# Two attentions on eight cores: steps that alternate between head pairs, contexts of four heads in half slots, maxima rows added by GpSimd

## The chip, the cores and the metric

One Trainium2 chip, eight cores, all running the same program. Cores share nothing; each computes a part. The metric is the device time of the slowest core, in microseconds (us). Engines are named as in the profile: PE is the matmul engine (PEld its weight loads), DVE the vector engine, ACT the scalar engine, POOL GpSimd, SP the queue that issues loads.

## The reference, cut to what matters

Eight blocks run one after the other on x, of 4 x 512 tokens of width 128, each added to x after a layer norm. Two of them are attentions, and only they are changed. The first is one self-attention over 512 tokens, with rotary positions; the second is a pyramid of four:

```python
# block 3 (16 heads of width 8)
scores = einsum('bhqd,bhkd->bhqk', q, k) / sqrt(HD); probs = softmax(scores)
ctx = einsum('bhqk,bhkd->bhqd', probs, v)
# block 5: the same over every 1st, 2nd, 4th, 8th token, each with its own weights
for lvl in range(4): outs.append(_mha(query[:, ::2 ** lvl, :], ...))
current = outs[-1]
for lvl in (2, 1, 0): current = upsample(current) @ up_w[lvl].T + up_b[lvl] + outs[lvl]
```

The others are a phase memory, feed-forward mixtures of experts, and a recurrent mixing block.

## The kernel before, in words

Each core holds one sequence of 512 tokens with the 128 features on the partitions. `attention` (L865) computes both attentions. A head is 8 wide, so the queries and keys are laid out anew: four "quads", in each of which four "groups" of 32 rows hold one head each (8 rows of it are the head's, others carry the maxima). The matmuls `picked` (L1037) make that layout, one half of the quads per `Pick`.

The work is a list of steps. A step is one quad and one tile of 128 keys against 512 queries (several of them at the smaller levels) for two of the four groups, its "pair". There are 32 steps in the first attention and 44 in the second: 2 and 2 for the levels of 64 and 128 tokens, 8 for 256, 32 for 512. Steps stand in blocks of four of one pair and then four of the other. All engines walk through slots, with `AHEAD` = 6 slots ahead of the first step. In slot s:

- PE computes the scores of step s+3 (L1095) into one of two pairs of banks (it waits for the exponential of step s+1), then peak scores, with queries and keys exchanged, of a later step (L1061), half by half. Each half waits until DVE has reduced the former content of its bank. Where a group of maxima is complete it turns them (L1077), and last it multiplies the exponentials of step s with the values (L1114), two groups in two 32-column parts of the array.
- DVE reduces the peak scores to maxima (L1318, two per step). After four steps it splits the negated maxima into a high and a low part (L1328, L1329).
- ACT takes the exponentials (L1229), copies the turned maxima into two rows of each group in the stack of queries (L1220, one copy per group of heads) so that the scores come out with the maximum taken off, and copies a complete bank of contexts (L1238, L1236).
- POOL only clears memory at the start, and in the first attention makes one low part (L1391) and adds a bias.

`Peaks` groups have four steps: their batches of peak scores must be done 6 slots ahead of their first step, they are turned in the slot after, and the group's first scores wait for the rows. The product in fp32 runs as two instructions for each matmul of the code, so that a step of 512 queries has four L1114 matmuls. The sums of a level lie in two banks (or in one, below 512), and `averaged` (L1118) brings sums and averages into the natural order of features; ACT inverts the sums by Ln and Exp (L1244, L1246), and DVE multiplies (L1335). For the last bank this is one chain over 512 columns, and in the second attention the last level's product (L1134, L1136) and the sum into X (L1377) follow it; in the first attention it is L1381.

Of the kernel before, what the change touches and what calls it, by code (L numbers as in the profile page):

```python
# [74 lines left out]
class Kernel:  # L75
# [33 lines left out]
    "scalar": ["rows_kept", "expert_rows", "squared", "weights_high", "logs", "rstd", "gate_probs", "silu", "h_hi", "sines", "sigmoids", "gelus", "part_high", "values_by_act", "values_copied", "peak_rows", "probs", "bank_kept", "level_kept", "stacked_by_act"],  # L109
    "vector": ["dve_step", "weights_high_first", "weights_low_dve", "h_lo_dve", "x_high", "retrieved", "half_retrieved", "hidden_normed", "normed", "routed", "weighted", "silu_up", "angle_reduced", "magnitude_sum", "memories", "context_centred", "rotated", "part_low", "biased", "peak_found", "peaks_split", "upsampled", "mixed", "key_clamped", "averaged", "windowed", "stacked_by_dve"],  # L110
    "gpsimd": ["pool_step", "x_low", "waved", "turned_back", "weights_low", "h_lo", "part_low_pool", "weighted_waves", "key_values", "gated", "decayed", "own_weights", "own_windows"],
# [659 lines left out]
RINGS = 4  # L771
LAG = 3
AHEAD = 6
# [59 lines left out]
class Bank:  # L833


    def __init__(self, number, level, quads):
        self.number, self.level, self.quads = number, level, quads
        self.first_step = self.last_step = None
        self.first_of_pair = {}


class Pick:


    def __init__(self, number, bundle, of, half, bank, by_act, after):
        self.number, self.bundle, self.of, self.half, self.bank, self.by_act, self.after = number, bundle, of, half, bank, by_act, after
# [18 lines left out]
def attention(k, bundles_of, x, natural, one_rows, rope=None, combine=None):  # L865
# [11 lines left out]
    for level in levels:  # L877
# [6 lines left out]
        for first in range(0, len(blocks), by_quad):  # L884
            for pair in range(2):
                for n in range(first, first + by_quad, per_step):
                    bank = next(b for b in level_banks if blocks[n][0] in b.quads)
                    if bank.first_step is None:
                        bank.first_step = len(steps)
                    bank.last_step = len(steps)  # L890
                    bank.first_of_pair.setdefault(pair, len(steps))
                    steps.append(Step(level, pair, blocks[n:n + per_step], bank))
# [5 lines left out]
    for level in levels:  # L898
        own = [n for n, step in enumerate(steps) if step.level is level]
        for n in range(0, len(own), min(4, len(own))):  # L900
            part = own[n:n + min(4, len(own))]
# [22 lines left out]
    def turn_bank(slot):  # L924
        return CONTEXT + 1 - (steps[slot].bank.number % 2 if slot >= 0 else 0)

    def banks_before(slot):

        return steps[slot].bank.number if slot >= 0 else 0
# [10 lines left out]
    with ExitStack() as st:  # L940
# [8 lines left out]
        probs = k.sb("probs", [P, RINGS, 2, BANK], stack=st)  # L949
        if combine:  # L950
# [14 lines left out]
        if rope:  # L965
            picks = [Pick(0, bundles[0], 0, 0, 4, True, None), Pick(1, bundles[0], 1, 0, 6, False, None),
                     Pick(2, bundles[0], 0, 1, 0, True, None), Pick(3, bundles[0], 1, 1, 2, True, None)]
            first_picks, late_picks = picks[:2], {start: picks[2:]}
        else:
            c, f = bundles  # L970
            picks = [Pick(0, c, 0, 0, 4, True, None), Pick(1, c, 1, 0, 6, False, None), Pick(2, c, 0, 1, 0, True, None), Pick(3, c, 1, 1, 4, False, 0),
                     Pick(4, f, 0, 0, 2, True, None), Pick(5, f, 1, 0, 0, True, 2), Pick(6, f, 0, 1, 2, True, 4), Pick(7, f, 1, 1, 0, True, 5)]
            first_picks, late_picks = picks[:4], {start: picks[4:6], start + 1: picks[6:]}
# [13 lines left out]
        def keep_pick(pick):  # L987

            to = (pick.bundle.queries, pick.bundle.keys)[pick.of][:, 2 * pick.half:2 * pick.half + 2, :]
            return to, ps[:, pick.bank:pick.bank + 2, 0:pick.bundle.width]  # L990
# [18 lines left out]

        with nc.Block() as block:  # L1010

            @block.tensor
            def _(pe):
                turned_groups, averaged_levels = [], []
# [21 lines left out]
                def picked(pick):  # L1036
# [5 lines left out]
                    for n in range(2):  # L1042
                        quad = 2 * pick.half + n
# [5 lines left out]
                def peak_scores(g, n):  # L1049
                    step, number = g.steps[n], g.first_batch + n  # L1050
                    level = step.level
                    if n == 0:

                        for of in range(2):
                            stacked(pe, max((p for p in picks if p.bundle is level.bundle and p.of == of and p.half <= g.quads[-1] // 2), key=lambda p: p.number))
# [9 lines left out]
                def peaks_turned(g, slot):  # L1065
# [3 lines left out]
                    pe.wait_ge(sig("values_by_act").sem, sig("values_by_act").at(count))  # L1069
                    pe.wait_ge(sig("peak_rows").sem, sig("peak_rows").at(g.number))  # L1070
                    pe.wait_ge(sig("bank_kept").sem, sig("bank_kept").at(banks_before(slot)))
                    pe.wait_ge(sig("normed").sem, sig("normed").at(len(averaged_levels)))
# [8 lines left out]
                def scores(step):  # L1081
                    level = steps[step].level
                    if step == 0:

                        for pick in picks[-2:]:
# [13 lines left out]
                def context(step):  # L1099
                    level, bank, blocks = steps[step].level, steps[step].bank, steps[step].blocks  # L1100
                    if step == bank.first_step:

                        pe.wait_ge(sig("values_by_act").sem, sig("values_by_act").at(count))

                        pe.wait_ge(sig("bank_kept").sem, sig("bank_kept").at(bank.number - 1))
                        pe.wait_ge(sig("peak_rows").sem, sig("peak_rows").at(len(turned_groups)))
                        pe.wait_ge(sig("normed").sem, sig("normed").at(len(averaged_levels)))
                    pe.wait_ge(sig("probs").sem, sig("probs").at(step + 1))
                    for i, (quad, t) in enumerate(blocks):
                        at = quad // 2 * level.seq if level.in_one else 0  # L1110
                        for half in range(2):
                            group = steps[step].group(half)
# [794 lines left out]
```

## Time and profile before

| | us |
|---|---|
| median of 3 runs (558.8 to 559.4) | 559.24 |
| the profiled execution | 557.86 |
| its span on the slowest core (1) | 556.1 |
| spans of the eight cores | 548.7 to 556.1 |

| engine | busy us | share of the span |
|---|---|---|
| PE | 469.2 | 84% |
| DVE | 331.9 | 60% |
| ACT | 290.2 | 52% |
| POOL | 174.6 | 31% |

The busy time of PE is modelled from the starts of its instructions and includes their latency. The first attention lies between about 124 and 217 us of the span, the second between about 275 and 410. In views that group by line, a line's count covers both.

### The profile page before, as it was taken

How to read it: one execution, taken by the hardware profiler on the slowest of the kernel's cores; microseconds unless marked ns; L12 is line 12 of the kernel's file. 1: busy time of each engine (PE TensorE's matmuls, PEld its weight loads, DVE VectorE, ACT ScalarE, POOL GpSimd, SP SyncE). 2: the span in 40 equal slices, each digit the busy share in tenths (PEclk: the TensorE clock that was granted, in tenths of full speed). 3: DMA queues.
4: the chain of work that ended last, by engine and by line, in shares of the span. 5: the costliest groups of instructions: out<-in, count | busy, mean ns of one | idle time of the engine just before them, and what ended most of it. 6: DMA issues, size and time to landing. Idle time of an engine off the chain costs nothing. (4 is left out here: it accounts for less than half of the span.)

```text
span 556.1 us, 6487 instructions; the slowest of 8 cores (548.7 to 556.1 us)
## 1 busy us (share of the span) xinstructions
PE 469.2 (84%) x2143; PEld 278.2 (50%) x2143; DVE 331.9 (60%) x622; ACT 290.2 (52%) x478; POOL 174.6 (31%) x153
## 2 busy tenths in 40 slices
PE   4837969887999997999696999999977898867797
PEld 2426537653523323578464754333334666534586
DVE  4581368936657721587254547566116899784576
ACT  3244536552366763555345667567533665533565
POOL 1660248952000000386300000000004889470075
PEclk9869689999579998999997569999997999996999
DMA  4630006210000000160200000000036653100043
GB/s 128 202 122 0 0 24 169 38 39 0 0 1 0 2 0 1 23 196 12 91 1 1 1 1 1 0 1 0 2 87 234 152 106 84 63 1 1 1 115 68
DMA packets 13681, 27.33 MB, mean 49 GB/s; under 512 B 1824, under 2 KB 4520, under 8 KB 13520
## 3 DMA queue, kind: packets, MB, share of 16 engines
q1 hardware_dynamic: 13648, 26.91, 17.9%
q8 instruction: 18, 0.29, 0.2%
q14 instruction: 15, 0.12, 0.1%
HBM read 26.69 MB, written 0.22 MB: 48 GB/s over the span
## 5 line engine op out<-in xcount | busy, mean ns | idle before, releaser
L1318 DVE TENSOR_REDUCE peak<-ps 128x1 f32<-128x512 f32 (+3 forms) x152 | 96.8, 678 | 59.7 <-PE ps L1061 59.6
L528 POOL TENSOR_TENSOR hl<-hw,hh 128x512 fp32r<-128x512 f32 (+1 forms) x76 | 105.3, 1406 | 47.8 <-ACT hh L430 47.8
L1229 ACT ACTIVATE probs<-ps 128x1024 f32<-128x1024 f32 (+1 forms) x76 | 76.5, 1012 | 42.8 <-PE ps L1095 41.9
L1114 PE MATMUL ps<-probs,spread 128*32 128x512 f32 (+3 forms) x384 | 85.0, 549 | 1.4 <-issue 1.3
L264 POOL TENSOR_TENSOR w_lo<-raw_weights,w_hi 128x768 fp32r<-128x768 f32 x13 | 23.8, 1836 | 161.6 <-DVE w_hi L251 160.4
L430 ACT ACTIVATE hh<-hw 128x512 fp32r<-128x512 f32 (+1 forms) x80 | 45.7, 571 | 47.5 <-DVE hw L493 46.3
L493 DVE TENSOR_TENSOR hw<-hw,row_ring 128x512 f32<-128x512 f32 (+1 forms) x60 | 60.1, 1002 | 3.7 <-DMA row_ring<-expert_rows 1.7
L1061 PE MATMUL ps<-keys,queries 32*128 32x512 f32 (+3 forms) x192 | 54.8, 465 | 3.8 <-DVE peak L1318 3.6
L481 DVE TENSOR_TENSOR hw<-sg,u_ps 128x512 f32<-128x512 f32 (+1 forms) x80 | 48.2, 607 | 10.5 <-PE u_ps L364 5.7
L410 ACT ACTIVATE sg<-g_ps 128x512 f32<-128x512 f32 (+1 forms) x80 | 42.2, 530 | 12.4 <-PE g_ps L364 11.5
L1095 PEld LDWEIGHTS ps<-queries,keys 32*128 32x128 f32 (+1 forms) x192 | 19.0, 217 | 57.3 <-issue 37.4
L1095 PE MATMUL ps<-queries,keys 32*128 32x512 f32 (+3 forms) x192 | 42.9, 483 | 3.7 <-ACT keys L1200 3.1
L520 POOL TENSOR_TENSOR x_lo<-xn,x_hi 128x512 fp32r<-128x512 f32 (+1 forms) x4 | 4.6, 1149 | 114.5 <-DVE x_hi L443 114.5
L354 PE MATMUL g_ps<-x_hi,w_hi 128*128 128x512 f32 (+1 forms) x80 | 33.1, 413 | 5.1 <-issue 4.5
L378 PE MATMUL o_ps<-hl,w_hi 128*128 128x512 f32 (+1 forms) x80 | 31.0, 387 | 6.1 <-POOL hl L528 5.8
L1220 ACT ACTIVATE queries<-ps 2x512 fp32r<-2x512 f32 (+1 forms) x48 | 27.4, 570 | 14.3 <-PE ps L1077 13.8
L1061 PEld LDWEIGHTS ps<-keys,queries 32*128 32x128 f32 (+1 forms) x192 | 27.0, 216 | 15.4 <-DVE peak L1318 12.7
L374 PE MATMUL o_ps<-hh,w_hi 128*128 128x512 f32 (+1 forms) x80 | 29.7, 371 | 1.3 <-ACT hh L430 1.3
L364 PE MATMUL g_ps<-x_lo,w_hi 128*128 128x512 f32 (+1 forms) x80 | 30.3, 378 | 0.2
L355 PE MATMUL g_ps<-x_hi,w_lo 128*128 128x512 f32 (+1 forms) x80 | 30.0, 374 | 0.0
L355 PE MATMUL u_ps<-x_hi,w_lo 128*128 128x512 f32 (+1 forms) x80 | 29.8, 372 | 0.0
L354 PE MATMUL u_ps<-x_hi,w_hi 128*128 128x512 f32 (+1 forms) x80 | 29.8, 372 | 0.0
(280 smaller groups left out, 787.2 us busy)
## 6 DMA issues: line engine op xcount, KB each, us to landing
row_ring<-expert_rows SPq DMA_DIRECT2D x37, 256.0 KB, 4.3
raw_weights<-in_mlp SPq DMA_DIRECT2D x20, 384.0 KB, 8.4
row_ring<-expert_rows SPq DMA_DIRECT2D x17, 128.0 KB, 4.4
mats_levels<-in_mats_levels SPq DMA_DIRECT2D x1, 1216.0 KB, 6.4
mats_mixing<-in_mats_mixing SPq DMA_DIRECT2D x1, 832.0 KB, 4.6
mats_first<-in_mats_first SPq DMA_DIRECT2D x1, 768.0 KB, 5.1
row_ring<-expert_rows SPq DMA_DIRECT2D x3, 192.0 KB, 3.5
picked_bf<-in_picks SPq DMA_DIRECT2D x1, 512.0 KB, 10.8
```

What stands on the lines that cost most here:

```text
L354: pe.matmul(at, weight(w_hi, j, which), hi[:, :], start=True, stop=False)
L355: pe.matmul(at, weight(w_lo, j, which), hi[:, :], start=False, stop=False)
L410: act.activation(sg[:, j % RING, :], g_ps[:, j % 2, 0:width], ACT.Silu).then_inc(sig("silu").sem, 1)
L430: act.activation(hh[:, j % RING, :], hw[:, j % RING, :], ACT.Copy).then_inc(sig("h_hi").sem, 1)
L481: dve.tensor_tensor(hw[:, slot, :], sg[:, slot, :], u_ps[:, j % 2, 0:width], ALU.mult).then_inc(sig("silu_up" if j < weights.routed else " ...
L493: dve.tensor_tensor(hw[:, slot, :], hw[:, slot, :], row, ALU.mult).then_inc(sig("weighted").sem, 1)
L528: pool.tensor_tensor(hl[:, slot, :], hw[:, slot, :], hh[:, slot, :].bitcast(F32), ALU.subtract).then_inc(sig("h_lo").sem, 1)
L1061: last = pe.matmul(ps[0:level.tile, PEAKS + half, i * level.seq:(i + 1) * level.seq], level.queries[rows, quad, level.at(t)], level.keys[r ...
L1095: last = pe.matmul(score_ps(step, half)[:, i * level.seq:(i + 1) * level.seq], level.keys[rows, quad, level.at(t)], level.queries[rows, qu ...
L1114: last = pe.matmul(ps[group * ROWS:(group + 1) * ROWS, CONTEXT + bank.number % 2, at:at + level.seq], values, probs[0:level.tile, step % R ...
L1229: act.activation(probs[0:tile, step % RINGS, :, 0:used], ps[0:tile, at:at + 2, 0:used], ACT.Exp, scale=SOFTMAX_SCALE).then_inc(sig("probs" ...
L1318: dve.tensor_reduce(to, of, AX.X, ALU.max).then_inc(sig("peak_found").sem, 1)
```

## The change

- Steps alternate: one quad and tile for the first pair, then the same for the second.
- A slot's contexts no longer belong to one step. The two steps of a quad and tile are taken together, over two slots, one slot late (slots 1 to `total`): in each slot all four groups, with half of the query columns (256 of 512), or half of the blocks at smaller levels. The ring of exponentials has six places in place of four; ACT still takes them four slots ahead.
- Groups of maxima have eight steps at the 512 level. ACT copies the turned bank whole to SBUF, and POOL adds it into the stack of queries. `AHEAD` is 7.
- The picks of the fine level are made one quad at a time in slots -5, -3, 0, 1, 8, 9, 16 and 17, in the bank that is free for turning, one of them kept by DVE; in the first attention all four picks stand ahead of the values.
- The last bank is copied, averaged, inverted, multiplied and added in halves of 256 columns. The first half of the averaging runs in the last two slots, in two parts.

```diff
-RINGS = 4
+RINGS = 6
+EXPS = 4
-AHEAD = 6
+AHEAD = 7
...
-            for pair in range(2):
-                for n in range(first, first + by_quad, per_step):
+            for n in range(first, first + by_quad, per_step):
+                for pair in range(2):
...
+        together = min(2 * level.tiles if level.tiles == 4 else 4, len(own))
...
-            first_picks, late_picks = picks[:2], {start: picks[2:]}
+            first_picks, late_picks = picks, {}
...
+            late_picks = {slot: Pick(4 + n, f, n % 2, (n // 2,), turn_bank(slot), n != 1) for n, slot in enumerate((-5, -3, 0, 1, 8, 9, 16, 17))}
...
+        last_ps = [[ps[:, bank, 0:CH] for bank in (turn_bank(total), PEAKS + 1)], [ps[:, bank, 0:CH] for bank in (SCORES, SCORES + 1)]]
...
+                def contexts(step, part):
+                    level, bank, blocks = steps[step].level, steps[step].bank, steps[step].blocks
+                    if len(blocks) > 1:
+                        first, several, columns = part * len(blocks) // 2, len(blocks) // 2, slice(0, level.seq)
+                    else:
+                        first, several, columns = 0, 1, slice(part * level.seq // 2, (part + 1) * level.seq // 2)
...
+                    pe.wait_ge(sig("probs").sem, sig("probs").at(step + 2))
+                    for i in range(first, first + several):
+                        quad, t = blocks[i]
...
+                        for group in range(GROUPS):
...
+                            last = pe.matmul(ps[group * ROWS:(group + 1) * ROWS, CONTEXT + bank.number % 2, at + columns.start:at + columns.stop], values,
+                                             probs[0:level.tile, (step + group // 2) % RINGS, group % 2, i * level.seq + columns.start:i * level.seq + columns.stop],
...
+                    if slot > 0:
+                        contexts((slot - 1) // 2 * 2, (slot - 1) % 2)
...
+                def peak_rows_copied(g, slot):
                     act.wait_ge(sig("peaks_turned").sem, sig("peaks_turned").at(g.number + 1))
...
+                    act.activation(rows_in_sb[:, g.number % 2, 0:used], ps[:, turn_bank(slot), 0:used], ACT.Copy).then_inc(sig("rows_copied").sem, 1)
...
-                    act.wait_ge(sig("context_sums").sem, sig("context_sums").at(step + 1 - RINGS))
+                    act.wait_ge(sig("context_sums").sem, sig("context_sums").at((step - RINGS) // 2 * 2 + 2))
...
+                for g in peaks:
+                    stack = g.level.queries[:, g.cut()[0], :]
+                    pool.wait_ge(sig("rows_copied").sem, sig("rows_copied").at(g.number + 1))
...
+                    pool.tensor_tensor(stack, stack.bitcast(F32), rows, ALU.add).then_inc(sig("peak_rows").sem, 1)
```

## Rows read from the trace of the kernel before

**Rows 1.** The page, costliest groups: busy us, mean ns; idle before, and its releaser.

```profile
L1318 DVE TENSOR_REDUCE peak<-ps 128x1 f32<-128x512 f32 (+3 forms) x152 | 96.8, 678 | 59.7 <-PE ps L1061 59.6
```

**Rows 2.** Timeline, first attention: start us, us, engine, line, operands [idle before <-releaser].

```profile
162.20 1.05 PE L1114 MATMUL ps<-probs,spread 128*32 128x512 f32 x4
...
165.29 0.18 PEld L1061 LDWEIGHTS ps<-keys,queries 32*128 32x128 f32 x1 [0.28 <-DVE peak L1318]
...
165.72 1.05 PE L1114 MATMUL ps<-probs,spread 128*32 128x512 f32 x4
...
166.70 0.50 PE L1095 MATMUL ps<-queries,keys 32*128 32x512 f32 x2
...
167.18 1.05 PE L1114 MATMUL ps<-probs,spread 128*32 128x512 f32 x4
...
167.28 1.29 DVE L1318 TENSOR_REDUCE peak<-ps 128x1 f32<-128x512 f32 x2 [0.58 <-PE ps L1061]
...
168.62 0.18 PEld L1061 LDWEIGHTS ps<-keys,queries 32*128 32x128 f32 x1 [0.17 <-DVE peak L1318]
...
169.64 1.05 PE L1114 MATMUL ps<-probs,spread 128*32 128x512 f32 x4
```

**Rows 3.** Timeline, first attention, slots without peaks (202.19) and contexts alone (206.42).

```profile
201.76 0.50 PE L1095 MATMUL ps<-queries,keys 32*128 32x512 f32 x2
...
202.19 1.05 PE L1114 MATMUL ps<-probs,spread 128*32 128x512 f32 x4
203.17 0.50 PE L1095 MATMUL ps<-queries,keys 32*128 32x512 f32 x2
...
206.42 2.77 PE L1114 MATMUL ps<-probs,spread 128*32 128x512 f32 x12
```

**Rows 4.** Timeline, second attention, level of 256 tokens: contexts of one slot.

```profile
332.03 1.06 PE L1114 MATMUL ps<-probs,spread 128*32 128x256 f32 x8
```

**Rows 5.** Timeline, start of the first attention.

```profile
135.91 3.84 DVE L1318 TENSOR_REDUCE peak<-ps 128x1 f32<-128x512 f32 x6 [1.68 <-PE ps L1061]
...
149.98 1.29 DVE L1318 TENSOR_REDUCE peak<-ps 128x1 f32<-128x512 f32 x2 [0.28 <-PE ps L1061]
...
154.60 1.92 PE L1114 MATMUL ps<-probs,spread 128*32 128x512 f32 x4 [0.28 <-issue]
...
157.18 1.92 PE L1114 MATMUL ps<-probs,spread 128*32 128x512 f32 x4
```

**Rows 6.** Windows, PE: stretch, its us, PE busy (instructions), granted clock, DMA share, GB/s.

```profile
140.00:154.00 14.00, 13.20 (x37) 0.50 0.00 0
...
313.00:329.00 16.00, 15.95 (x122) 0.50 0.00 1
332.00:390.00 58.00, 56.62 (x301) 1.00 0.00 1
```

**Rows 7.** Timeline: a subtraction on POOL, and three exponentials back to back.

```profile
128.46 1.27 POOL L1391 TENSOR_TENSOR low<-source,high 128x512 fp32r<-128x512 f32 x1 [3.11 <-ACT high L1189]
...
312.68 3.10 ACT L1229 ACTIVATE probs<-ps 128x1024 f32<-128x1024 f32 x3
```

**Rows 8.** Timeline, end of the first attention: copy of the last bank, sum into X.

```profile
212.14 0.60 ACT L1238 ACTIVATE bank_sums<-ps 128x512 f32<-128x512 f32 x1 [4.52 <-PE ps L1114]
...
216.03 0.69 DVE L1381 TENSOR_TENSOR X<-X,ctx 128x512 f32<-128x512 f32 x1
```

**Rows 9.** Timeline, second attention: first maxima; contexts of slots 6 and 30; an averaging; last bank.

```profile
289.73 0.75 DVE L1318 TENSOR_REDUCE peak<-ps 64x4 f32<-64x256 f32 x2 [1.66 <-PE ps L1061]
...
329.52 1.39 PE L1114 MATMUL ps<-probs,spread 128*32 128x256 f32 x8
...
350.43 1.10 PE L1123 MATMUL ps<-bank_sums,to_natural 128*128 128x64 f32 x8
...
379.39 1.05 PE L1114 MATMUL ps<-probs,spread 128*32 128x512 f32 x4
...
404.30 0.60 ACT L1238 ACTIVATE bank_sums<-ps 128x512 f32<-128x512 f32 x1 [4.21 <-PE ps L1114]
```

More of the change, by code:

```diff
@@ L1041, in picked @@
                     pe.wait_ge(low.sem, low.at(1 if rope else 2 * bundle.number + 2))
-                    for n in range(2):
-                        quad = 2 * pick.half + n
+                    for n, quad in enumerate(pick.quads):
                         to = ps[:, pick.bank + n, 0:bundle.width]
@@ L1054, in peak_scores @@
                         for of in range(2):
-                            stacked(pe, max((p for p in picks if p.bundle is level.bundle and p.of == of and p.half <= g.quads[-1] // 2), key=lambda p: p.number))
+                            stacked(pe, max((p for p in picks if p.bundle is level.bundle and p.of == of and p.quads[0] <= g.quads[-1]), key=lambda p: p.number))
                     for half in range(2):
@@ L1169, in _ @@
-                        averaged_levels.append(level)
+                        turn_bank_free(slot)
+                        for of in range(2):
+                            for half in range(2):
+                                averaged(level, of, half, ps[:, turn_bank(slot), of * BANK // 2:of * BANK // 2 + level.seq], slice(0, level.seq), of == 0 and half == 0)
+                        averaged_levels.append(level)
+                    if slot == total - 2:
+                        turn_bank_free(slot)
+                        if combine:
+                            pe.wait_ge(sig("level_kept").sem, sig("level_kept").at(LEVELS - 1))
+                        else:
+                            pe.wait_ge(sig("peak_found").sem, sig("peak_found").at(2 * total))
+                        for c, columns in enumerate(CHUNKS):
+                            averaged(levels[-1], 0, 0, last_ps[0][c], columns, True)
@@ new lines, in _ @@
+                    for c, columns in enumerate(CHUNKS):
+                        pe.matmul(product_ps[c], up_w(0), fine[0][:, columns], start=True, stop=False)
+                for of in range(2):
+                    for c, columns in enumerate(CHUNKS):
+                        pe.wait_ge(sig("bank_kept").sem, sig("bank_kept").at(len(banks) + c))
+                        averaged(levels[-1], of, 1, last_ps[of][c], columns, False)
+                for c in range(NC if combine else 0):
+                    last_product(c)
```

183 lines of the change are left out of this document (92 added, 91 removed).

## The prediction

> **What bounds the kernel now.** I read the cores first (548.7 to 556.1 us, all alike), then the page's costliest groups: the maxima on DVE are the largest DVE item, 152 of them [rows 1]. They belong to the two attentions, so I went to the timeline of the first. Slots are counted by the context matmuls (L1114): slot 0 begins at 154.60, slot 3 at 162.20, slot 7 at 169.64 [rows 2, 5], so four slots with one turn of maxima take 7.44 us.
>
> Inside that stretch no engine is full; PE and DVE form a loop of two slots [rows 2]. At 165.29 PE gets the second half bank of peak scores, for which it had waited on DVE. 0.43 later the contexts begin (165.72) and take 0.98 (166.70 is the next slot's scores). The next peak scores go out 0.11 behind the scores, and DVE starts on them at 167.28, 0.47 later. Its two reductions take 1.29, and 0.05 later (168.62) PE is released again. 0.43+0.98+0.11+0.47+1.34 = 3.33 us for two slots, 1.67 a slot. The turn (a transposing product of the maxima) adds 7.44-4x1.67 = 0.77. Without peaks a slot is 1.41: 0.43 of scores and 0.98 of contexts [rows 3], while ACT needs 1.03 for an exponential [rows 7].
>
> Both attentions begin at the lower of TensorE's levels: granted clock 0.50 (1.2 GHz) from 140 to 154 and from 313 to 329 us, though PE is nearly always busy; later it is 1.00 (2.4 GHz) [rows 6]. At the low level a slot of peaks alone is 1.29+0.28 = 1.57 on DVE, and a slot with contexts 2.58 (154.60 to 157.18), of which the contexts are 1.9 and scores and peaks 0.7 [rows 5].
>
> **The change, part by part.**
>
> Contexts. A slot now issues 8 matmuls of 256 columns into four 32-column parts of the array in place of 4 of 512 into two. Two parts do work side by side: three slots' contexts back to back take 2.77, 0.92 each [rows 3], for four instructions that each stream 512 columns twice. No row shows four parts. The count of instructions is free: 8 of 256 columns on two parts last 1.06 in the row, where 4 of 512 last 1.05 [rows 3, 4]. If four parts run at once, the stream halves to 0.43-0.46 and the 0.12 of change-over stays: 0.57. Bounds: 0.45 (change-over gone) and 0.98 (no gain). I take 0.57, since row parts already run four wide: two score and two peak matmuls take 0.48 (166.70 to 167.18) where two scores alone take 0.43 [rows 2, 3]. By the Trainium skill (TensorE: Matmul & The Clock Gate, Packing small matmuls) three column tiles were measured at 2.38 times one, under the ideal. By that rule contexts would come to an estimated 0.66, and the sum would be some 4 us smaller; no row here settles it.
>
> Order of pairs. Scores run 3 slots ahead and peaks an odd number of slots further, so the two always use different row parts: 0.48 each time (now every second time). This is in the loop's 0.43+0.11, so I add nothing. A slot with peaks becomes (0.43+0.57+0.11+0.47+1.34)/2 = 1.46. DVE alone would allow 1.29+0.05, the lower bound.
>
> Groups of eight steps. Turns of the 512 level fall from 8 to 4 per attention; with 0.77 each, that is counted below where they lie. ACT's two row copies per group become one copy of 128x512 (0.60 [rows 8]), and POOL adds the rows into the queries. The nearest POOL row is 1.27 for the same size [rows 7]. The add sits between turn and the group's first scores: 0.6+1.3 against three slots of 1.46 = 4.4, behind an exponential of 1.03 on ACT. I cost it at nothing, covered by these three slots; if the cover fails, PE holds scores and all contexts behind them (third rival). Nothing else waits on POOL there, and SP is not touched.
>
> First attention. Eight batches of maxima stand ahead of the first turn, four before. They start at 135.9+0.3 (two picks moved ahead). Three at 1.29 and five at 1.57 end at 147.9; +1.2 for split and turn at the low level (an estimate from 0.77), +7 slots x 1.57: first contexts, slot 1, at 160.1, against 157.18 now [rows 5]. That is a loss of 2.9. At the low level scores and peaks take 0.7, contexts 1.0 in place of 1.9, and by the loop a slot comes to about 1.9; with the turn in slot 2, slot 4 begins at 160.1+3x1.9+1.2 = 167.0. Slots 4 to 17: 14x1.46+0.77 = 21.2, so 188.2. Slot 18, with the last turn: 1.84. Slots 19 to 28 have no peaks: PE needs 0.43+0.57 = 1.0, so ACT's 1.03 is next; 10x1.07 = 10.7. Four slots of contexts alone at 0.45 and two stretches of averaging of 0.43 (256 columns a part, for the last bank) give 2.7. Contexts end at 203.4; now ACT takes the last bank at 212.14 [rows 8]. Gain 8.6.
>
> Last bank in halves. Copy, averaging, logarithm, exponential and product follow each other now from 212.14 to the sum into X at 216.03+0.69, 4.6 us [rows 8]. In halves ACT and PE or DVE work beside each other: each of ACT's six pieces is an estimated 0.4, somewhat over half of 0.60, and the chain comes to 3.3. Gain 1.3 for each attention.
>
> Second attention. DVE has, from 289.73 [rows 9], 1.5 for the smallest level, nine batches at 1.57, three splits (0.4), one pick (0.65, as one reduction of its size) and three turns (1.2): 310.8, or 309.5 for slot 1, as the first few batches still run at the full level. The fine level's picks are now issued one quad at a time inside the slots, so they no longer stand ahead of the first scores. Slots 2 to 5 hold two batches each: slot 6 at 309.5+1.9+12.6 = 324.0, against 329.52 now. Slots 6 to 29: 24x1.46 = 35.0, three turns 2.3, three averagings of 1.0 [rows 9], four picks of 0.5 (two 512-column streams each): 366.4, against 379.39. Slots 30 to 40: one turn 0.8, 11x1.07, three small products 1.5 (an estimate, as an averaging each at most): 380.4. The end 2.7: 383.1, against 404.30 [rows 9]. Gain 21.2, and 1.3 at the end.
>
> **Sum.** 8.6+1.3+21.2+1.3 = 32.4. The profiled execution took 557.9 (span 556.1), so 525.5; the median of the runs is 1.4 above it, so 527. All else (feed-forward stages, loads) has the same instructions.
>
> **The rivals.**
>
> Two parts at a time. If four column parts don't run at once, contexts stay 0.98. Peak slots become 1.67 again (38x0.21 = 8.0), slots without peaks 1.41 (21x0.34 = 7.1), the ends 2x1.7, low-level slots 3: 21.5 less, so 548. For it: no row with four. Against: the row parts' 0.48.
>
> The low clock stays (slower). A slot has less PE time in it, and the stretch from 313 to 329 stays at 0.50 with PE busy 15.95 of 16 us [rows 6], so busy time alone does not lift the level. If it held through both attentions, contexts take 1.0, scores and peaks 0.7, the loop 2.0: 38x0.56 = 21.3; slots without peaks 1.7 against 1.07, 21x0.63 = 13.2; turns, picks, averagings and ends some 13. That is 47.5, so 575. It decides from where the low level lasts through two thirds of the slots. Against it: the same multiplications are packed into less time on the whole array.
>
> Late rows. If turn, copy and POOL's add exceed the three slots by 1 us in each of the ten later groups, 10 us go: 537. For it: ACT's copy stands behind an exponential that itself waits for scores. Against: 4.4 us of room, 3.0 needed.
>
> That the change does not shorten the contexts is the first rival.
>
> **How the numbers follow.** Forecast 0.62, two parts 0.14, late rows 0.14, low clock 0.06, some other stall that takes all 0.04. The range: low end, slots at DVE's 1.34 (38x0.12 = 4.6), change-over gone and starts 4 us earlier: 515. High end: the first rival, 548, which takes in the third. A measurement of this kernel can tell about 0.2% from no change. Faster 0.89, same 0.02, slower 0.09.
>
> **What would show it.** Contexts (8 matmuls of 256 columns) followed by scores after 0.57 show four parts; after 0.98, two. Exponentials every 1.46 us amid peaks and every 1.07 after them show the loop and ACT's bound. The granted clock should be 0.50 only until soon after the first contexts. PE waiting for POOL ahead of scores shows late rows. I am wrong if the spacing of the contexts between slots 4 and 17 is over 1.6 us at the full level, or if the first contexts come past 162 us.

## The result and the profile after

The changed kernel takes 577.43 us (median of 4 runs, 574.25 to 581.35) against 559.02 us of the kernel before on the same chip: ratio 1.0317, 95% interval [1.0263, 1.0372]. It is slower. The forecast was 527 us; its second rival, the low clock that stays, had been worked out at 575. The profiled execution took 574.25 us. Disturbed executions are left out of every ratio in this document, so that a ratio need not be the quotient of the two medians beside it.

The view of the cores of the changed kernel, its fastest and its slowest; before, all eight lay between 548.7 and 556.1 us:

```profile
core 0: 555.6 us, clock 0.834
...
core 6: 572.5 us, clock 0.803
```

The mean clock of before's cores was 0.904 to 0.916. The page (slowest core, 6), costliest groups, which answer to [rows 1]: busy us, mean ns; idle before, and its releaser:

```profile
L1356 DVE TENSOR_REDUCE peak<-ps 128x1 f32<-128x512 f32 (+3 forms) x152 | 97.1, 679 | 57.1 <-PE ps L1073 57.0
...
L1123 PE MATMUL ps<-probs,spread 128*32 128x256 f32 (+2 forms) x640 | 73.5, 560 | 1.0 <-ACT keys L1229 1.0
L1440 POOL TENSOR_TENSOR queries<-queries,peak_rows 128x512 fp32r<-128x512 f32 (+1 forms) x12 | 14.7, 1221 | 166.6 <-ACT peak_rows L1247 166.6
```

DVE's maxima are what they were, and in the attentions PE never waits for POOL. What differs is the clock. Windows of core 6: its us, busy us of PE, PEld, DVE, ACT and POOL (instructions), then the granted clock, DMA share, GB/s:

```profile
158.00:200.00 42.00, 41.88 (x253) 14.78 (x252) 22.57 (x40) 22.18 (x25) 3.80 (x3) 0.50 0.01 1
...
360.00:372.00 12.00, 12.00 (x76) 5.53 (x75) 5.71 (x11) 4.46 (x6) 0.00 (x0) 0.54 0.01 1
372.00:397.00 25.00, 22.41 (x133) 9.70 (x129) 11.29 (x20) 12.92 (x17) 2.53 (x2) 0.64 0.00 1
397.00:413.00 16.00, 16.00 (x87) 5.67 (x88) 1.51 (x10) 8.69 (x11) 0.00 (x0) 0.50 0.00 0
```

The same stretch of the kernel before, core 1:

```profile
160.00:205.00 45.00, 44.62 (x214) 14.33 (x210) 28.64 (x54) 32.98 (x38) 0.00 (x0) 1.00 0.00 1
```

Before, the level rose from 0.50 (1.2 GHz) to 1.00 (2.4 GHz) at 159.5 us on core 1, 5 us after the first contexts (on the eight cores at 156 to 160 us). In the changed kernel it stays at 0.50 through nearly the whole first attention, on every core, with PE busy 41.88 of 42 us, and rises at 212 to 218 us. In the second, on core 6, it is 0.50 from 296 to 347, again from 361 to 385, and from 392 to 419.

I measure an attention from its first maxima to the start of its last sum into X (first attention of core 6: 134.05 to 222.52, 88.5 us). For all eight cores, us:

| | attention 1 | attention 2 |
|---|---|---|
| before | 79.7 to 80.7 | 117.1 to 119.7 |
| predicted, from core 1 of before | 80.1-9.9 = 70.2 | 119.7-22.5 = 97.2 |
| after, cores 0 and 5 | 87.7 | 116.4 |
| after, core 6 | 88.5 | 132.9 |

The eight cores run the same instructions on like data, so cores 0 and 6 are an experiment made by chance. Windows of core 0, whose level came back:

```profile
360.00:372.00 12.00, 9.53 (x88) 4.49 (x92) 7.29 (x15) 6.49 (x11) 0.42 (x1) 0.99 0.01 1
372.00:397.00 25.00, 24.11 (x188) 10.40 (x180) 11.08 (x27) 16.87 (x22) 2.12 (x2) 0.87 0.00 1
397.00:413.00 16.00, 14.24 (x99) 8.01 (x92) 3.09 (x10) 6.84 (x15) 0.00 (x0) 1.00 0.10 27
```

In the 25 us from 372 core 0 issues 188 matmuls at a clock of 0.87 and core 6 133 at 0.64. Outside the attentions little changes: 145.9 to 147.4 us behind them (before 145.7 to 147.0), and 70.8 to 74.8 us between them (before 72.7 to 73.8). Cores 4 and 5 take 78.1 and 77.3 us there, as their clock stands at a third value, 0.81, from 214 or 216 to 284 us; neither is the slowest core.

Timeline of core 6, low-level slots, which answer to [rows 5]:

```profile
158.05 1.08 PE L1123 MATMUL ps<-probs,spread 128*32 128x256 f32 x8
...
159.06 0.79 PE L1104 MATMUL ps<-queries,keys 32*128 32x512 f32 x2
...
161.61 1.27 POOL L1440 TENSOR_TENSOR queries<-queries,peak_rows 128x512 fp32r<-128x512 f32 x1 [12.28 <-ACT peak_rows L1247]
...
162.74 1.02 ACT L1255 ACTIVATE probs<-ps 128x1024 f32<-128x1024 f32 x1 [1.21 <-PE ps L1104]
...
164.48 1.02 ACT L1255 ACTIVATE probs<-ps 128x1024 f32<-128x1024 f32 x1 [0.72 <-PE ps L1104]
...
166.69 1.02 ACT L1255 ACTIVATE probs<-ps 128x1024 f32<-128x1024 f32 x1 [1.18 <-PE ps L1104]
```

Contexts last 159.06-158.05 = 1.01 us at the low level, where before they took 1.9 there: four parts do run at once. But two slots take 166.69-162.74 = 3.95, 1.97 each, and slots without peaks 1.74 (exponentials at 201.33 and 203.06), against 1.67 and 1.41 before at the full level. The denser slots at the low level are longer than the old ones at the full level.

### The profile page after: what moved, and what is told of

It is laid out like the page before. It is cut to its first block and busy times, and to the rows that moved or that the text cites. A ratio compares the mean times of both kernels' runs of the same rounds, so it can differ in the third digit from the quotient of the medians.

```text
span 572.5 us, 6964 instructions; the slowest of 8 cores (555.6 to 572.5 us)
## 1 busy us (share of the span) xinstructions
PE 488.2 (85%) x2387; PEld 291.7 (51%) x2387; DVE 330.2 (58%) x611; ACT 270.4 (47%) x451; POOL 189.6 (33%) x165
## 5 line engine op out<-in xcount | busy, mean ns | idle before, releaser
L1073 PE MATMUL ps<-keys,queries 32*128 32x512 f32 (+3 forms) x192 | 77.1, 605 | 9.0 <-DVE peak L1356 7.6
L1123 PE MATMUL ps<-probs,spread 128*32 128x256 f32 (+2 forms) x640 | 73.5, 560 | 1.0 <-ACT keys L1229 1.0
L1440 POOL TENSOR_TENSOR queries<-queries,peak_rows 128x512 fp32r<-128x512 f32 (+1 forms) x12 | 14.7, 1221 | 166.6 <-ACT peak_rows L1247 166.6
L493 DVE TENSOR_TENSOR hw<-hw,row_ring 128x512 f32<-128x512 f32 (+1 forms) x60 | 58.9, 982 | 5.1 <-DMA row_ring<-expert_rows 3.1
L1104 PE MATMUL ps<-queries,keys 32*128 32x512 f32 (+3 forms) x192 | 59.3, 631 | 0.1
L1073 PEld LDWEIGHTS ps<-keys,queries 32*128 32x128 f32 (+1 forms) x192 | 34.8, 256 | 29.5 <-DVE peak L1356 26.6
L1104 PEld LDWEIGHTS ps<-queries,keys 32*128 32x128 f32 (+1 forms) x192 | 24.9, 273 | 47.5 <-issue 40.8
L1123 PEld LDWEIGHTS ps<-probs,spread 128*32 128x32 f32 (+1 forms) x640 | 16.4, 136 | 29.6 <-issue 27.0
L364 PE MATMUL g_ps<-x_lo,w_hi 128*128 128x512 f32 (+1 forms) x80 | 30.7, 384 | 0.2
```

Of the source, the lines that this page charges most:

```text
L493: dve.tensor_tensor(hw[:, slot, :], hw[:, slot, :], row, ALU.mult).then_inc(sig("weighted").sem, 1)
L1073: last = pe.matmul(ps[0:level.tile, PEAKS + half, i * level.seq:(i + 1) * level.seq], level.queries[rows, quad, level.at(t)], level.keys[r ...
L1104: last = pe.matmul(score_ps(step, half)[:, i * level.seq:(i + 1) * level.seq], level.keys[rows, quad, level.at(t)], level.queries[rows, qu ...
L1123: last = pe.matmul(ps[group * ROWS:(group + 1) * ROWS, CONTEXT + bank.number % 2, at + columns.start:at + columns.stop], values, probs[0:l ...
```

## The experiments

A filler is a matmul of 128x512 in bf16 over the whole array into a score bank that is about to be overwritten; it adds nothing to the result. `k.keep_warm(pe, bank, n)` issues n of them. In some of the experiments some cores show a clock of 0.81, neither of the two levels, until about 206 us; those cores are left out of what is compared for the first attention, where others are there. Every ratio is against the kernel before on the same chip.

### Which part of the change holds the level down: contexts on two parts again

```diff
-                    if len(blocks) > 1:
-                        first, several, columns = part * len(blocks) // 2, len(blocks) // 2, slice(0, level.seq)
-                    else:
-                        first, several, columns = 0, 1, slice(part * level.seq // 2, (part + 1) * level.seq // 2)
+                    first, several, columns = 0, len(blocks), slice(0, level.seq)
...
-                        for group in range(GROUPS):
+                        for group in (2 * part, 2 * part + 1):
```

> The changed kernel with the contexts as before it in one respect: in each slot two groups with all 512 query columns (4 matmuls on two 32-column parts) instead of four groups with half of them. The ring, the slot late, the alternation of pairs, the groups of eight and POOL's rows stay. Theory A (what lifts the level is the time for which contexts stream, not how full the array is): contexts take 1.85 at the low level, the clock rises within some 10 us of the first contexts and stays at 1.00; contexts 0.98, and the time is 545 to 555. If the low level came from the alternation of pairs or the groups of eight instead: the clock stays at 0.50, slots of 2.5 us, and the time is 600 or more.

Measured: 574.86 us, ratio 1.0123 [1.0031, 1.0216]. Windows, core 0:

```profile
164.00:205.00 41.00, 40.55 (x190) 10.60 (x188) 19.97 (x34) 26.88 (x28) 3.29 (x3) 0.99 0.00 1
```

With everything else of the change kept, the level leaves 0.50 at 164 to 172 us on all eight cores by itself, 5 to 8 us after the first contexts, and attention 1 takes 79.6 us (cores 0 and 1, which go to 1.00) against 87.7. So it is the contexts on four parts of 256 columns that keep the level low in the first attention, though each of their slots is shorter. In attention 2 the level stays low for the same 48 us at the start (core 1: 289 to 337; before 24 to 31 us), so there the contexts are not the only cause. Behind that stretch, though, it never stays at 0.50 for more than 3.4 us at a time up to the end of the contexts, where the changed kernel has stretches of 7 to 27 us. Attention 2 takes 127.1 to 128.9 us, and the whole misses Theory A's 545 to 555.

### Fillers spread over the slots

One filler ahead of every step's scores, and ahead of every half batch of maxima before the first scores:

```diff
+                        if slot < -LAG:
...
+                            k.keep_warm(pe, ps[:, SCORES + half, :], 1)
...
+                    k.keep_warm(pe, ps[:, SCORES + step % 2 * 2, :], 1)
```

> The changed kernel with one more matmul over the whole array (128x512, its result overwritten by the scores that follow) ahead of each step's scores, and one ahead of each half batch of peak scores before the first scores. Theory A (the granted clock of 0.50 through both attentions is the whole loss): the clock goes to 1.00 soon after the start and stays; contexts take 0.57 instead of 1.01, slots with peaks 1.5 to 1.7, and the time falls from 577 to 530 to 540. Theory B (the level follows from something the extra work doesn't touch, or the extra work costs what it gives): the clock stays at 0.50, each slot gets 0.4 longer, and the time is 590 or more. Theory C (groups of eight steps and the way over POOL are the loss): the clock rises but the time stays above 560.

Measured: 587.02 us, ratio 1.0339 [1.0235, 1.0443]. Windows, core 1:

```profile
140.00:172.00 32.00, 32.00 (x77) 11.72 (x77) 19.38 (x33) 6.51 (x7) 1.26 (x1) 0.50 0.00 1
175.00:205.00 30.00, 29.21 (x238) 10.59 (x234) 19.47 (x34) 19.50 (x21) 2.55 (x2) 0.96 0.01 1
```

The level rises at 176 to 182 us instead of 212 to 218 and stays to the end of attention 1; but the fillers at the low level cost time, the first contexts come 30.7 to 34.7 us after the first maxima (24.4 without), and attention 1 takes 84.8 to 88.8. The ratio is the changed kernel's own (1.0317) within its interval: the fillers cost what they give, and Theory A's 530 to 540 is far off. PE's busy time does not tell the level: it is busy 32.00 of 32 us at 0.50.

The same filler ahead of each step's scores in the kernel before:

> The kernel before with one extra whole-array matmul ahead of each step's scores. It tells how much of a gain belongs to the extra matmuls alone. In the kernel before the level is 0.50 for 20 us of each attention. Theory A: the level rises some us earlier (worth up to 10 us in both), but each of 76 slots gets 0.2 us longer (15 us), so 555 to 570, well above the changed kernel with the same extra matmuls. If the extra matmuls alone gave the gain, it would be under 545.

Measured: 583.34 us against 565.7 on that chip, above the 555 to 570 expected; in attention 1 all eight cores stand at 0.81 from about 160 to 206 us, so that it can't be compared. In attention 2 the level rises no earlier than before (0.50 for 26 to 28 us), and where it is 1.00 the fillers only cost: 127.0 to 127.4 us against 117.1 to 119.7.

### Two fillers at the start, and ahead of the first six steps

```diff
+                            k.keep_warm(pe, ps[:, SCORES + half, :], 2)
...
+                    if step < 6:
+                        k.keep_warm(pe, ps[:, SCORES + step % 2 * 2, :], 2)
```

> The changed kernel with two extra whole-array matmuls (128x512) ahead of each half batch of peak scores before the first scores and ahead of the scores of steps 0 to 5, none later. Theory A1 (the level, once high, is held by the changed slots, as by those before): clock 1.00 from the start of the contexts to their end, 530 to 540. Theory A2 (the changed slots hold too little to keep the level): 1.00 at the start, then 0.50 again within 10 to 20 us in both attentions, 560 to 575.

Measured: 598.92 us, ratio 1.0476 [1.0301, 1.0651], outside both expectations. Two cores (6 and 7) held level 1.00 through the whole of attention 1, and took 72.6 us for it, of which 44.9 from the first contexts on; the prediction has 46.2 for that (160.1 to 206.7, less the last sum's 0.4). Cores 0, 2, 3 and 4 stood at 0.81 and took 78.8 to 79.0. Cores 1 and 5 fell from 0.81 to 0.50 at 187 and 197 us and took 90.7 and 88.3: their slots did not hold 0.81. Attention 2 was low again for long stretches (128.7 to 146.8 us).

The fillers ahead of the first scores alone, in the first attention:

> The changed kernel with two extra whole-array matmuls ahead of each half batch of peak scores before the first scores, in the first attention alone, so that its clock is at the high level when the slots begin. Theory A1 (the level alone makes the difference, and the slots hold it): where no core is held down by anything else, 1.00 throughout, 45 us from the first contexts to the sum into X instead of 63, and 72 to 74 for the attention instead of 87.7; the second attention as in the changed kernel; 560 to 567 in all. Theory A2: the level falls soon after the first contexts, 85 or more.

Measured: 582.45 us, ratio 1.0409 [1.0371, 1.0447]. Windows, core 0:

```profile
138.00:150.00 12.00, 12.00 (x39) 3.65 (x38) 8.47 (x13) 0.00 (x0) 0.00 (x0) 1.00 0.00 0
...
160.00:205.00 45.00, 44.59 (x257) 16.14 (x258) 25.08 (x43) 23.96 (x26) 3.80 (x3) 0.50 0.00 1
```

The level was held at the start and fell at 157 to 162 us, where the fillers end and slots of scores and peaks without contexts follow; then it stayed at 0.50 for 61 to 65 us (attention 1: 90.6 to 92.4), as in Theory A2. A level that is kept up ahead of the slots is lost again; it has to be 1.00 where the dense slots begin.

### One burst of fillers where the dense slots begin

```diff
+                    k.keep_warm(pe, ps[:, SCORES + step % 2 * 2, :], 16 * (step == 4))
```

> The changed kernel with one burst of 16 extra whole-array matmuls (128x512) ahead of the scores of step 4, in each attention, just before the first contexts; nothing else is added. The burst costs 3.4 to 6.9 us an attention. Theory A1 (the changed slots hold the high level once they have it): in the first attention the clock goes to 1.00 at the burst and stays to the end, and from the first maxima to the sum into X it takes 72 to 76 us where the changed kernel took 87.7. Theory A2 (they hold too little): the clock rises for 3 to 15 us and falls again, and this stretch takes 88 to 94.

Measured: 569.89 us, ratio 1.0156 [1.0083, 1.0229]. Windows, core 3:

```profile
136.00:158.00 22.00, 19.64 (x40) 8.71 (x40) 18.74 (x31) 4.70 (x6) 1.26 (x1) 0.60 0.00 0
158.00:163.00 5.00, 5.00 (x21) 1.82 (x20) 0.85 (x2) 0.10 (x1) 0.00 (x0) 0.71 0.01 3
163.00:205.00 42.00, 40.72 (x367) 16.72 (x366) 22.78 (x40) 30.59 (x32) 3.84 (x3) 1.00 0.00 1
```

One burst brings the level to 1.00 and the slots of the changed kernel hold it, on all eight cores: 367 matmuls in 42 us, where they were 253. Attention 1 takes 73.0 to 74.0 us instead of 87.7, burst included. Here the forecast's slots can be read. Timeline, core 3:

```profile
158.06 5.00 PE L98 MATMUL ps<-ident_bf 128*128 128x512 bf16 x16
...
163.42 0.64 PE L1124 MATMUL ps<-probs,spread 128*32 128x256 f32 x8
...
163.99 0.49 PE L1105 MATMUL ps<-queries,keys 32*128 32x512 f32 x2
...
170.13 0.64 PE L1124 MATMUL ps<-probs,spread 128*32 128x256 f32 x8
...
173.04 0.64 PE L1124 MATMUL ps<-probs,spread 128*32 128x256 f32 x8
...
191.62 10.01 ACT L1256 ACTIVATE probs<-ps 128x1024 f32<-128x1024 f32 x10 [0.47 <-PE ps L1105]
```

Contexts 163.99-163.42 = 0.57, two slots with peaks 173.04-170.13 = 2.91 (1.46 each), ten slots without peaks in 10.01. From the first contexts to the end it takes 45.2 us, where the prediction has 46.2.

In attention 2 the burst at step 4 raises the level for 7 us only (303 to 310 on core 0), and attention 2 takes 125.5 to 136.6 us. The same burst placed at step 16 there:

> As the kernel with a burst, but in the second attention the 16 extra matmuls stand ahead of step 16, where the contexts of the 512 level have begun. If the slots of the 512 level hold the high level and those of the small levels (two batches of maxima a slot, short contexts) don't, the second attention is at 1.00 from the burst to its end and takes 105 to 115 us from the first maxima to the sum into X; with the burst at step 4 it would take 116 to 130. If neither holds it, both take 120 to 135.

Measured: 567.56 us, ratio 1.0148 [1.0107, 1.0189]; attention 2 120.0 to 136.6 us, as where neither holds it. The level rises at 331 to 341 and falls at 350 to 355 on six cores, at 359 and 363 on the others. Timeline, core 0, where it falls at 350.7 and, after a rise at 360.9, at 364.4:

```profile
346.60 0.64 PE L1124 MATMUL ps<-probs,spread 128*32 128x256 f32 x8
...
349.52 1.08 PE L1131 MATMUL ps<-bank_sums,to_natural 128*128 128x64 f32 x8 [1.18 <-ACT keys L1230]
...
363.94 0.70 PE L1086 MATMUL ps<-ident_r,peak_parts 128*128 128x128 f32 x4 [2.28 <-DVE ctx L1374]
```

PE stands still for 1.18 us here: the averaging of a small level needs the bank in which a late pick still waits for ACT's copy. In the kernel before no pick is made among these slots. A second wait, of 2.28 us, follows: the next turn needs the bank out of which DVE still reads the next averaging. On five cores the level falls within 2 us of the end of the first wait; on core 6 it outlasts the first by 13 us and falls 1.7 us after the second.

### The averagings moved away from the late picks

```diff
-        averaged_in = {fine_start + 5 + 4 * n: level for n, level in enumerate(levels[:-1])}
+        averaged_in = {fine_start + (7, 12, 15)[n]: level for n, level in enumerate(levels[:-1])}
```

> The changed kernel with only the averagings of the small levels moved from slots 17, 21 and 25 to slots 19, 24 and 27; no filler. If TensorE's wait for the late picks' copies near 349 us is what brings the low level back in attention 2, the second stretch at level 0.50 (373 to 397 us on core 6 of the changed kernel) gets shorter or goes, and attention 2 takes 112 to 122 us on most cores, against 116 to 133; attention 1, where there is nothing moved that binds, stays at 87.7 us and at level 0.50; in all 562 to 572 us. By the rival (the small waits in each slot at the low level are enough) attention 2 is spread over 116 to 133 us as before and the whole is 573 to 580 us.

Measured, without any filler: 573.8 us, ratio 1.0147 [1.0089, 1.0204]; attention 2 113.6 to 126.1 us against 116.4 to 132.9. The move takes away both waits: PE has none over 0.9 us left there. In attention 2 the middle of the eight cores goes from 126.9 to 123.3 us, about the two waits' own 3.5. But the time is the rival's, and the waits were not the only thing that lets the level fall: seven cores still have a stretch at 0.50 of 23 us or more that begins at 382 to 392.

With bursts at step 4 (attention 1) and step 10 (attention 2):

> The changed kernel with 16 filler matmuls ahead of the scores of step 4 in attention 1 and of step 10 in attention 2, and with the averagings of the small levels moved from slots 17, 21 and 25 to slots 19, 24 and 27, away from the slots of the late picks, whose copies TensorE waited for at 349 us in the run with the late burst. The theory (the changed kernel is slow only because its slots run at the low level, and the level falls again where TensorE stands still): attention 1 as with the burst before, 73 to 74 us with contexts of 0.57 us; attention 2 keeps level 1.00 from its burst to its end on most cores and takes 108 to 114 us, against 125.6 with the burst at step 4 or step 16 and 117 to 120 before; in all 545 to 556 us, below the kernel before. The rival (the fall of the level in attention 2 has nothing to do with that wait): the level falls again near slots 16 to 20 wherever the averagings stand, attention 2 stays at 120 to 137 us, and the whole at 565 to 572 us.

Measured: ratio 0.983 [0.9752, 0.9908], which rests on two executions of six (555.49 and 557.75 us). Windows of core 0 and then of core 3:

```profile
376.00:386.00 10.00, 10.00 (x58) 3.70 (x56) 0.68 (x5) 5.33 (x6) 1.11 (x1) 0.50 0.00 0
```

```profile
376.00:386.00 10.00, 10.00 (x94) 4.23 (x90) 1.52 (x10) 8.68 (x11) 0.54 (x1) 1.00 0.01 2
```

Three cores kept the level here and took 116.3 to 116.6 us for attention 2, five lost it at 371 to 377, for 24 to 27 us, and took 125.9 to 127.4: 58 matmuls in 10 us or 94. The spans are 541.6 to 542.4 and 552.4 to 556.0 us. On all eight the level had already been at 0.50 for 3.4 us from 364 to 367 on, during the averaging of the level of 256 tokens, without a wait of PE of over 0.55 us since the burst: a wait is not needed for a fall.

### What four parts are worth at the full level

The same kernel with the contexts on two parts, as in the first experiment:

> The same kernel as with the bursts and the moved averagings, but the contexts on two of the array's parts with 512 query columns, as they were in the kernel before. Both theories have level 1.00 here from the burst on; this tells what four parts at once are worth at that level. By the price in the trace (0.98 us for eight contexts on two parts, 0.57 us on four): 0.41 us in each slot with contexts that TensorE bounds, so attention 1 takes 73.5 + 28 x 0.41 = 85 us if slots on two parts are bound by TensorE alone, and 80 to 82 us if the slots without peaks shrink only from 1.41 to 1.07 us (24 x 0.34 = 8 us); attention 2 likewise 8 to 12 us above the run with four parts. By the rival that four parts only seem shorter in the records, attention 1 takes the same 73 to 74 us.

Measured: 574.95 us. Attention 1 takes 81.0 and 81.9 us on the cores at 1.00 (5 and 4) against 73.0 to 74.0, attention 2 127.4 against 116.3. Timeline, core 5:

```profile
179.30 1.05 PE L1121 MATMUL ps<-probs,spread 128*32 128x512 f32 x4
180.28 0.49 PE L1105 MATMUL ps<-queries,keys 32*128 32x512 f32 x2
...
182.62 1.05 PE L1121 MATMUL ps<-probs,spread 128*32 128x512 f32 x4
```

Contexts 0.98, two slots 3.32: the numbers of [rows 2]. The gain by four parts, 8 us in attention 1, is what the terms give for it: 14 slots at 0.21, 10 at 0.34 and 1.7 at the end, 8.0. But with two parts no core loses the level in attention 2 (1.00 on all eight from 338 to 348 us to the end of the contexts), not at the averaging either, where with four parts all eight did and five lost it for long. With the run on two parts above this says that four parts make the level easy to lose and slow to come back in attention 2 as well.

### A third burst

```diff
-                    k.keep_warm(pe, ps[:, SCORES + step % 2 * 2, :], 16 * (step == (10 if combine else 4)))
+                    k.keep_warm(pe, ps[:, SCORES + step % 2 * 2, :], (16 * (step == 10) + 12 * (step == 36) if combine else 16 * (step == 4)))
```

> The changed kernel with the averagings moved and the bursts ahead of step 4 (attention 1) and step 10 (attention 2), and with 12 more filler matmuls ahead of the scores of step 36 of attention 2: there, at 374 us, the level fell to 0.50 on five of eight cores of the run with two bursts, stayed there for 24 us, and these cores took 126 us for attention 2 where the three that kept level 1.00 took 116.3 us. The theory (a burst raises the level whenever it stands at 0.50, and slots without peaks keep it): attention 2 takes 116.3 us and up to 12 x 0.22 = 2.6 us on the cores whose level had not fallen, and 118 to 122 us on the others; slowest core 545 to 551 us of span, 547 to 553 us in all, ratio 0.975 to 0.99 against the kernel before. The rival (the level at the end of attention 2 is set by what the chip as a whole draws, not by what one core's TensorE is given): five or so cores fall all the same, take 126 to 129 us, and the whole stays at 555 to 560 us, a ratio of 0.99 to 1.00.

Measured: 557.15 us against 563.95 (12 and 17 runs), ratio 0.9914 [0.9865, 0.9962]: 0.9% below the kernel before. Windows of core 7, which had kept the level, and of core 3, which loses it at 376:

```profile
374.00:381.00 7.00, 6.88 (x52) 3.09 (x56) 0.74 (x6) 3.78 (x6) 1.27 (x1) 1.00 0.00 0
381.00:403.00 22.00, 20.24 (x155) 10.42 (x148) 3.84 (x15) 12.23 (x21) 0.00 (x0) 1.00 0.08 25
```

```profile
374.00:381.00 7.00, 6.74 (x47) 2.61 (x40) 1.34 (x8) 3.96 (x6) 1.27 (x1) 0.67 0.00 0
381.00:403.00 22.00, 21.07 (x155) 10.03 (x153) 3.45 (x15) 10.58 (x16) 0.00 (x0) 0.95 0.00 1
```

No core stays low for over 10.2 us at the end: attention 2 takes 119.0 to 123.4 us on all, the slowest span is 550.8. The time is 4 us above the upper end of the expectation (553), on a chip where the kernel before too takes 5 us more than in the first comparison, and the ratio just above its 0.99: the gain is there, but 0.9% and not 1 to 2.5%. A burst in the kernel before, which stands at 0.50 for 17 to 28 us of attention 1 and 24 to 31 of attention 2, was not tried, so how much of the 0.9% needs the change is not shown.

### The last bank in halves, in the kernel before

The copy, averaging, inversion, product and sum of the last bank as the change has them, nothing else:

```diff
-                kept(banks[-1])
-                inverted(levels[-1], ps[:, SCORES, :])
+                for c in range(NC):
+                    last_kept(c)
+                for c in range(NC):
+                    last_inverted(c)
```

> The kernel before with one part of the change alone: the last bank copied, averaged, inverted, multiplied and added in halves of 256 columns. By the prediction 1.3 us less in each attention: ratio 0.995, from the copy of the last bank to the sum into X 3.3 us instead of 4.6 in the first. If the halves only add instructions, 1.000 or more.

Measured: 559.58 us, ratio 1.0001 [0.9964, 1.0037]. Timeline, core 0, which answers to [rows 8]:

```profile
213.36 0.66 ACT L1272 ACTIVATE bank_sums<-ps 128x256 f32<-128x256 f32 x2 [4.53 <-PE ps L1129]
...
216.72 0.42 DVE L1423 TENSOR_TENSOR X<-X,ctx 128x256 f32<-128x256 f32 x1
```

The chain takes 217.14-213.36 = 3.78 us against 4.58, so 0.8 less and not 1.3; two of them would be 1.6 us, which this measurement does not separate from nothing.

## Why the prediction was wrong

**The step that failed** is the clock in the sum. The terms of both attentions take level 1.00 from soon after the first contexts; the prediction says "the granted clock should be 0.50 only until soon after the first contexts". In attention 1 it stayed at 0.50 for 79 us. The rival that said so had 0.06, with the reason against it that "the same multiplications are packed into less time on the whole array". Two runs refute that reason: contexts on two parts let the level rise at 164 to 172 us, on four it doesn't rise until 212 to 218; and PE is busy 41.88 of 42 us meanwhile. The row that spoke for the rival, PE busy 15.95 of 16 us at 0.50 [rows 6], had been read rightly and weighed too low, and the range, which ends at the first rival's 548, left this one out. Its prices by slot held: 1.97 and 1.74 where it had 2.0 and 1.7. That its total of 575 lies so near 577 is partly luck: it had the low level through all of attention 2, where core 6 stood at 1.00 for some 30 us of the 133, and the terms mis-sized there (below) made up for that.

The Trainium skill (TensorE: Matmul & The Clock Gate, Part 1: The HAM clock gate) has the low state as the default, which activity releases. This trace agrees that something issued releases it, since 16 fillers did; busy time in the records does not (32.00 of 32 us at 0.50).

**The account**, core 6 of after against the sum for core 1 of before: attention 1 is 88.5-70.2 = 18.3 us over, attention 2 132.9-97.2 = 35.7 over, all else 5.2 under. That is 48.8 us, the whole difference of the spans (572.5 against 556.1-32.4 = 523.7).

- **Attention 1**, 18.3: the level alone. At 1.00 the stretch from the first contexts takes 45.2 us against 46.2 predicted.
- **Attention 2**, about 23 of 35.7: the level. The rest, some 12 us, was mis-sized terms, and would have missed had the level risen where the prediction has it. I read the first two from the rows below, of core 6 of after.

```profile
293.34 0.75 DVE L1356 TENSOR_REDUCE peak<-ps 64x4 f32<-64x256 f32 x2 [1.66 <-PE ps L1073]
...
306.29 0.80 PE L1057 MATMUL ps<-high,picks 128*128 128x512 f32 x1
306.89 0.63 PE L1058 MATMUL ps<-low,picks 128*128 128x512 f32 x1
...
317.28 0.65 PE L1123 MATMUL ps<-probs,spread 64*32 64x64 f32 x16 [0.97 <-ACT keys L1229]
...
325.75 1.08 PE L1123 MATMUL ps<-probs,spread 128*32 128x128 f32 x16
...
329.70 1.08 PE L1123 MATMUL ps<-probs,spread 128*32 128x128 f32 x16
...
336.82 1.08 PE L1123 MATMUL ps<-probs,spread 128*32 128x256 f32 x8
```

First contexts 317.28-293.34 = 23.9 us after the first maxima, not 19.8: three picks of the fine level (1.15 each: 306.29 to 307.44, where the scores go on) stand behind the first scores but still ahead of the first contexts, and a copy of a pick is waited for (0.97). The prediction, by which "they no longer stand ahead of the first scores", priced none of this on PE. From slot 1 to slot 6 it is 19.5 us, not 14.5: a slot with two batches takes 3.95, as scores and contexts stand between the batches, and not DVE's 3.15. The other 3 us are read from the run with bursts at steps 4 and 10, core 3: 45.8 us from slot 6 to slot 30 without the burst (42.4 predicted), 17.5 from there to the copy of the last bank (16.7) and 4.4 from there to the sum into X (3.8). The 45.8 hold 1.6 us of low level, which lies in the averaging of the level of 256 tokens. Its row there, the clock meanwhile, and then the same averaging in the kernel before, at 1.00:

```profile
365.14 3.64 PE L1131 MATMUL ps<-bank_sums,to_natural 128*128 128x256 f32 x8
```

```profile
365.20:368.40 3.20, 3.20 (x9) 0.50 0.02 5
```

```profile
367.92 1.99 PE L1123 MATMUL ps<-bank_sums,to_natural 128*128 128x256 f32 x8
```

It costs 2.0 us at the full level, where all three were priced by the row of the level of 64 at 1.0.

**What held:** contexts 0.98 to 0.57 (shown at the full level; 1.01 at the low one), so the first rival fell; slots with peaks 1.46; slots without 1.00 (1.07 predicted); the first contexts of attention 1 at +24.4 us from the first maxima (+23.9 predicted); POOL's add 1.27 and never waited for, so the third rival fell. The halves gave 0.8 in the first attention instead of 1.3.

**What stays open.** Why the first low stretch of attention 2 is 48 us, with the contexts on two parts too, where it was 24 to 31 before: the order of pairs, the picks in the slots or the groups of eight weren't tried alone. And what decides, from the same instructions, whether a core loses the level at about 375: PE's waits on cores 0 and 3 differ there by 0.01 us (0.83 and 0.82).

## What to carry to other kernels

A denser form of a stage is worth its price only at the level at which it was priced: write the sum at both granted clocks, and where the stage begins at 0.50 give the case that it stays there a real chance, however busy the rows show PE. Where a stage's own matmuls hold level 1.00 but don't reach it, one burst of whole-array matmuls at the point where the dense slots begin (5 us here) can be worth 14 us, while one such matmul in every slot brought nothing on balance. Look then, core by core, for where the level falls again. PE's waits of 1 to 2 us are worth taking away, but these runs also show falls without one.

## What the runs showed of the hardware that I had not expected

- The same slots are bistable: at 0.50 they stayed there (61 us in one run, 79 in another) with PE busy 44.59 of 45 us, and at 1.00 they stayed at 1.00 to the end of the attention (163 to 207 us) in a third with nothing but 16 fillers ahead.
- How long a fall lasts went with the contexts' form: in attention 2, from the first stretch at 0.50 to the end of the contexts, 3.4 us at most in the kernels with contexts on two parts, but up to 24 to 27 us in most of those with four.
- Eight matmuls of 256 columns on four 32-column parts take half the time of four of 512 on two at the low level (1.01 for 1.9 us) and 0.57 for 0.98 at the full one.
- A third value, 0.81, stood on six of eight cores of one execution until 205 us, two of them on the same die as two cores at 1.00. The Trainium skill (same page and section) tells of a limiter at 13/16 that takes a whole die when three of its cores run dense matmuls; the value agrees, the whole die does not.
